# A decoder of two layers: q and k rows by dimension and head, single 16-row loads, and the second feed-forward block in another order

## The chip, the core and the metric

The kernel runs on one core of a Trainium2 chip. Its engines are TensorE (PE, with weight loads shown as PEld), VectorE (DVE), ScalarE (ACT), GpSimd (POOL) and SyncE (SP), which here only issues DMAs. Each engine works through its own instructions in order and waits on semaphores. The metric is the device time of one execution, in microseconds (us). Before the change it is 2433.34 us, the median of three runs (2432.78 to 2435.36).

## What is computed

Six blocks, each added to its input x (4 batches, 1024 tokens, 256 features, float32) and followed by a normalisation to mean 0 and variance 1. Two of them matter here.

The first is causal self-attention with 16 heads of 16 dimensions:

```python
qkv = x @ in_proj_w.T + in_proj_b
scores = jnp.einsum('bqhd,bkhd->bhqk', q, k) * d ** (-0.5)
attn = jax.nn.softmax(jnp.where(mask, -jnp.inf, scores), axis=-1)
x = _layernorm(x + (attn @ v) @ out_proj_w.T + out_proj_b)
```

The last is a feed-forward block of 704 hidden features whose operands are rounded in blocks of 16 to a 4-bit format with a scale per block (fp4):

```python
gate, y = fp4_linear(x, w_gate), fp4_linear(x, w_up)
h = jax.nn.silu(gate) * y
x = _layernorm(x + fp4_linear(h, w_down))
```

Between them lie cross-attention, a feed-forward block, a retention block and an alignment by dynamic time warping. The change does not touch these.

## The kernel before, in words

The stages follow one another with a barrier of all engines after each. Within a stage the order of each engine's work is written out by hand.

`stage_constants` loads the first batch of x, the projection weights w_in (768 x 256) and w_out, the biases, and the other three batches of x, all on SP's queue. The input bias is loaded as single 4-byte elements, one column of 128 per partition. PE waits for the four loads of weights and biases (L209 to L213), turns the weights, eight 128 x 128 transposes for each half of the features, and DVE copies the result to w_inT and w_outT (L222, L223).

`stage_self_attention` works in 16 groups G of four heads, four for each batch b. PE projects q and k so that features stand on partitions. Scores must be as exact as in float32 but PE is fast in bfloat16, so each of q and k is split into three bfloat16 parts: ACT takes the first (`split_high`, L419), DVE the rest (`split_middle`, L498), POOL the second and the third (`split_rest`, L356, L357). `part[kind]` holds them, 64 partitions (4 heads of 16) for each group.

SP then stores the parts to a DRAM tensor parts_d (`store_parts`, L303) and loads them back (`load_stack`, L316) as a stack of 96 rows per head in Qs and Ks, six blocks of 16 rows, so that one matmul over 96 rows sums six products of parts. Some blocks are copies of the same part; these are loads with a broadcast dimension of 3 or 2 in front. Qs and Ks have a slot g for each of the four groups of a batch. Rows of a store in `part` are ordered by head and dimension, those of parts_d by dimension and head:

```python
sp.dma_start(parts_d[...].rearrange("o d h n -> (o h) d n"), part[kind][64 * half:...])
src = src.broadcast_to((times, n * HD0, GH * S))
```

PE computes each group's scores twice. First come 38 pieces (`piece`, L702, with the mask L706), of which DVE takes row maxima (`maxima`, L513). These are split in three, turned, and put in rows 96 to 98 of Qs by a DMA on ACT's queue (`place_maxima`, L466), against rows of ones in Ks. Then `scores` (L719) gives the transposed scores less the maximum, ACT takes the exponent (L453), POOL masks the diagonal blocks (L387) and PE weighs the values. Group 0's pieces come all before its scores. Later pieces of group G run beside the scores of the two groups ahead of it, and the projections of batch b + 1 beside groups 1 and 2 of batch b. POOL sets the rows of ones of Ks in one memset (L378) after its last split of the first batch, and then adds the output bias to x.

`stage_ffn1` runs 32 tiles of 128 tokens as a pipeline of steps n. Each engine works in a step on tiles at several ages, in this order:

- PE: `gate_up(n+1)` (L2429, banks 0 to 3), `turn_h(n-2)` (L2451, L2459), `expand(n+4)` (L2471), `turn_x(n+2)` (L2442), `down(n-2)` (L2481). `turn_x` and the second part of `turn_h` write the same bank, TX.
- ACT: `keep_gate` (silu), `rise` of x and of h (two parts of the rounding), `keep_h` (three copies of the transposed h to hqT), the normalisations, `keep_x`.
- DVE: `multiply` (h = gate * up) first, then the block maxima, statistics, scales and rounding of x(n+2), h(n) and h(n-1). L2600 for h is its last instruction in a step.
- POOL: h(n-1) over its scale (L2676), the rounded h(n-2) times its scale, hq (L2682), and the roots of the normalisations.

## Time and profile before

| | |
|---|---|
| Profiled execution | 2437.24 us |
| Its span, first to last instruction | 2435.5 us |
| PE busy | 1861.6 us (76%) |
| DVE busy | 1628.5 us (67%) |
| ACT busy | 1123.3 us (46%) |
| POOL busy | 606.4 us (25%) |
| DMA | 78.35 MB, mean 32 GB/s |
| Mean granted clock of PE | 0.899 of 2.4 GHz |

The times of instructions come from one execution under the profiler. A line such as L702 is the kernel's line; `banks` is the accumulator memory that PE writes. "Idle before" is the time in which the engine stood before an instruction, with what ended it. SPq and ACTq are those engines' issues of DMAs: their length is that of the issue and not of the transfer. A DMA share of 1 means all 16 DMA engines busy (the sum of packets in flight over 16, so that it can pass 1). A matmul's duration holds its way through the pipeline, so that the next starts before it ends.

### The profile page before, as it was taken

Reading aid. Unit: us, or ns where it says so; the run is one execution under the profiler, and the core shown is the slowest. Engines: PE = TensorE matmul, PEld = TensorE weight load, DVE = VectorE, ACT = ScalarE, POOL = GpSimd, SP = SyncE. Lnnn points to the kernel's source line nnn. Section 1 sums busy time; section 2 is a strip of 40 time slices with the busy share of each in tenths; the row PEclk is TensorE's granted clock in tenths of the full one; section 3 lists DMA queues with packets and bytes.
Section 4 is the critical chain, followed back from the end, with each engine's and each line's share of the span. In section 5 each row is a group of like instructions: output and inputs, shape, how many; then the busy total and the mean of one; then the engine's idle time right before and its main releaser. Section 6 shows DMA issues by size and latency. Waiting matters only on the chain. (4 is left out here: it accounts for less than half of the span.)

```text
span 2435.5 us, 30635 instructions
## 1 busy us (share of the span) xinstructions
PE 1861.6 (76%) x8952; PEld 1075.9 (44%) x8952; DVE 1628.5 (67%) x3869; ACT 1123.3 (46%) x3049; POOL 606.4 (25%) x957
## 2 busy tenths in 40 slices
PE   4698998989985499999668969787876010399997
PEld 2244443444434266666433424564442000266664
DVE  1676776857842267777653968555876688688885
ACT  1165665656662255655323857331115342244443
POOL 4223123132110011112100630241333000155554
PEclk8699999999998799999879989998998555699999
DMA  5303213133002500000100000003002100100000
GB/s 142 90 25 94 54 43 87 29 73 85 2 1 77 164 1 1 0 0 0 40 0 0 0 0 0 1 0 97 1 1 42 29 0 1 33 11 14 16 14 18
DMA packets 55416, 78.35 MB, mean 32 GB/s; under 512 B 19720, under 2 KB 44665, under 8 KB 51577
## 3 DMA queue, kind: packets, MB, share of 16 engines
q1 hardware_dynamic: 52985, 76.42, 11.9%
q8 instruction: 60, 0.98, 0.2%
q10 hardware_dynamic: 2304, 0.40, 0.1%
q14 instruction: 67, 0.55, 0.1%
HBM read 49.31 MB, written 27.10 MB: 31 GB/s over the span
## 5 line engine op out<-in xcount | busy, mean ns | idle before, releaser
L513 DVE TENSOR_REDUCE nm<-banks 128x1 f32<-128x512 f32 (+3 forms) x608 | 369.5, 656 | 177.6 <-PE banks L706 152.5
L453 ACT ACTIVATE PT<-banks 128x512 f32<-128x512 f32 (+3 forms) x768 | 345.4, 493 | 237.2 <-PE banks L719 231.7
L702 PE MATMUL banks<-Ks,Qs 96*128 96x512 bf16 (+3 forms) x768 | 237.9, 341 | 64.4 <-DMA Ks<-parts_d 53.3
L719 PE MATMUL banks<-Qs,Ks 99*128 99x512 bf16 (+3 forms) x768 | 251.0, 333 | 15.0 <-ACT PT L453 10.1
L1136 ACT ACTIVATE Pr<-banks,nmx 128x77 f32<-128x77 f32 x512 | 158.9, 330 | 90.1 <-DVE nmx L1010 87.1
L387 POOL TENSOR_SCALAR_AFFINE_SELECT PT<-PT 128x512 f32<-128x512 f32 x128 | 81.6, 637 | 419.5 <-ACT PT L453 419.5
L1464 PE MATMUL banks<-XT,wguT 128*128 x384 | 168.9, 603 | 18.8 <-DVE XT L1478 11.5
L734 PE MATMUL banks<-PT,V 128*32 128x512 f32 (+3 forms) x1536 | 164.4, 500 | 0.0
L2429 PE MATMUL banks<-wguT,h_xqT 128*128 128x352 f32 x512 | 162.6, 471 | 1.9 <-ACT h_xqT L2513 1.9
L1185 PE MATMUL banks<-G,xnT 128*128 (+2 forms) x384 | 151.8, 520 | 0.9 <-ACT xnT L1145 0.9
L719 PEld LDWEIGHTS banks<-Qs,Ks 99*128 99x128 bf16 x768 | 73.8, 98 | 177.4 <-ACT PT L453 122.5
L1217 PE MATMUL banks<-VW,PrT 128*128 (+3 forms) x640 | 144.9, 381 | 0.0
L702 PEld LDWEIGHTS banks<-Ks,Qs 96*128 96x128 bf16 x768 | 77.6, 101 | 111.3 <-DMA Ks<-parts_d 55.0
L1217 PEld LDWEIGHTS banks<-VW,PrT 128*128 128x128 f32 (+1 forms) x640 | 119.1, 190 | 15.8
L1464 PEld LDWEIGHTS banks<-XT,wguT 128*128 128x128 f32 x384 | 74.2, 194 | 113.0 <-issue 111.1
L2429 PEld LDWEIGHTS banks<-wguT,h_xqT 128*128 128x128 f32 x512 | 96.0, 192 | 60.9 <-issue 11.4
L1136 ACT ACTIVATION_READ_ACCUMULATOR Pr<-banks,nmx 128x1 f32 x512 | 107.2, 209 | 0.0
L706 PE MATMUL banks<-mask_qk,identb 128*128 128x128 bf16 x512 | 105.4, 230 | 0.0
L2471 PE MATMUL banks<-ctx,path 77*128 77x256 bf16 x96 | 16.7, 285 | 113.8 <-PEq L54 110.4
L1642 PE MATMUL banks<-XT,wguT 128*128 128x512 f32 x192 | 84.3, 602 | 21.9 <-PEq L54 21.9
L1099 POOL TENSOR_TENSOR xvar<-xmv,eps 128x1 f32<-128x1 f32 x64 | 12.2, 191 | 351.3 <-DVE xmv L995 199.8
L2481 PE MATMUL banks<-wdT,h_hqT 128*128 128x256 f32 (+1 forms) x384 | 94.9, 389 | 6.3 <-ACT h_hqT L2523 6.3
(349 smaller groups left out, 3894.3 us busy)
## 6 DMA issues: line engine op xcount, KB each, us to landing
parts_d<-part SPq DMA_DIRECT2D x96, 128.0 KB
Qs<-parts_d SPq DMA_DIRECT2D x16, 384.0 KB
Ks<-parts_d SPq DMA_DIRECT2D x16, 384.0 KB
vw_d<-vws SPq DMA_DIRECT2D x32, 154.0 KB
VW<-vw_d SPq DMA_DIRECT2D x4, 1152.0 KB
X<-in_x_dram SPq DMA_DIRECT2D x4, 1024.0 KB, 10.8
Qs<-parts_d SPq DMA_DIRECT2D x16, 256.0 KB
Ks<-parts_d SPq DMA_DIRECT2D x16, 256.0 KB
```

What stands on the lines that cost most here:

```text
L453: act.activation(PT[:, K % 3, h, 0:n], scores_at(G, k, h)[:, 0:n], ACT.Exp, scale=HD0 ** -0.5).then_inc(exp_done, 1)
L513: dve.tensor_reduce(out, a, AX.X, ALU.max, negate=True).then_inc(s_maxed, 1)
L702: mm = pe.matmul(o[:, a * stride:a * stride + k1 - k0], Qs[0:ROWS, G % NG, h, t * P:(t + 1) * P], Ks[0:ROWS, G % NG, h, k0:k1], start=True ...
L706: mm = pe.matmul(o[:, e - P:e], env.identb[:], env.mask_qk[:], start=False, stop=True, skip_group_check=True)
L719: mm = pe.matmul(o[:, 0:q1 - q0], Ks[0:ROWSM, G % NG, h, j * P:(j + 1) * P], Qs[0:ROWSM, G % NG, h, q0:q1], start=True, stop=True)
L734: mm = pe.matmul(psO[32 * h:32 * h + 32, q0 - 512 * c:512], V[:, (G // NG) % 2, j, GH * (G % NG) + h, :], PT[:, K % 3, h, 0:q1 - q0], star ...
L1136: ins = act.activation(Pr[:, u, h * KV:(h + 1) * KV], psS[:, u, k, (h - h0) * KV:(h - h0 + 1) * KV], ACT.Exp, bias=nmx[:, u, h:h + 1], acc ...
L1185: mm = pe.matmul(psS[:, u, k, 0:(h1 - h0) * KV], xnT[:, u, c, :], g, start=c == 0, stop=c == CH - 1)
L1217: mm = pe.matmul(psY[:, 0:D], PrT[0:w, u, c, :], v, start=c == 0, stop=c == KC - 1)
L1464: mm = pe.matmul(ps[:, m, :], env.wguT[:, c, k, m * P:(m + 1) * P], env.XT[:, c, bass.ds(BLK * b, BLK)], start=c == 0, stop=c == CH - 1)
L2429: mm = pe.matmul(ps[:, 2 * k + half, 0:HALF], xqT[:, u, c, :], env.wguT[:, c, k, half * HALF:(half + 1) * HALF], start=c == 0, stop=c == C ...
L2481: mm = pe.matmul(ps[:, Y, 0:D], hqT[0:w, u, c, :], env.wdT[0:w, c, :], start=c == 0, stop=c == M1 - 1)
```

## The change

In `stage_constants` w_in and w_out are loaded first, the bias comes as six rows of 128 on ACT's queue and is turned by PE, and each consumer waits for its own load. DVE's copy of w_inT puts the q and k columns of a group in the order dimension, head. Rows of `part` then have parts_d's order, and a store is 64 whole rows. Stores go half by half with a semaphore for each half, so that the load of a stack waits for its own group's halves. Each copy of a part in a stack is a load of its own, nine per stack in place of six. The ones of Ks are set by DVE for slot 0 and by POOL for the other three, for which PE waits before group 1.

In `stage_ffn1` PE's step becomes `turn_x(n+1)`, `down(n-3)`, `turn_h(n-2)`, `expand(n+4)`, `gate_up(n+1)`. ACT's becomes `keep_x(n+1)`, `keep_h(n-2)`, the rises, the first normalisation, `keep_gate(n+1)`, the last one. DVE's `multiply(n)` comes third, and statistics stand between dependent instructions.

```diff
             @block.sync
             def _(sp):
+                sp.dma_start(w_in[:], A["L0_attn_in_proj_w"].rearrange("(m p) c -> p m c", p=P)).then_inc(in_loaded, 16)
+                sp.dma_start(w_out[:], A["L0_attn_out_proj_w"].rearrange("(m p) c -> p m c", p=P)).then_inc(out_loaded, 16)
                 sp.dma_start(env.X[:, 0:TB, :], A["x"][0].rearrange("(t p) c -> p t c", p=P)).then_inc(env.x_loaded[0], 16)
-                sp.dma_start(w_in[:], A["L0_attn_in_proj_w"].rearrange("(m p) c -> p m c", p=P)).then_inc(loaded, 16)
...
-                with nc.allow_non_contiguous_dma(reason="a bias' column per partition"):
-                    sp.dma_start(env.b_in[:], A["L0_attn_in_proj_b"].rearrange("(m p) -> p m", p=P)).then_inc(loaded, 16)
-                sp.dma_start(env.b_out[:], A["L0_attn_out_proj_b"].partition_broadcast(P)).then_inc(loaded, 16)
+                sp.dma_start(env.b_out[:], A["L0_attn_out_proj_b"].partition_broadcast(P)).then_inc(env.b_out_loaded, 16)
                 for b in range(1, B):
                     sp.dma_start(env.X[:, TB * b:TB * b + TB, :], A["x"][b].rearrange("(t p) c -> p t c", p=P)).then_inc(env.x_loaded[b], 16)
-                sp.wait_ge(loaded, 64)
+
+            @block.scalar
+            def _(act):
+                act.dma_start(bias[:], A["L0_attn_in_proj_b"].rearrange("(m p) -> m p", p=P)).then_inc(bias_loaded, 16)
 
...
             @block.tensor
             def _(pe):
-                pe.wait_ge(loaded, 64)
                 pe.wait_ge(made, 7)
+                pe.wait_ge(in_loaded, 16)
                 for c in range(CH):
-                    for m in range(8):
-                        w = w_in[:, m, c * P:(c + 1) * P] if m < 6 else w_out[:, m - 6, c * P:(c + 1) * P]
-                        mm = pe.transpose(env.ps[:, c * 1024 + m * P:c * 1024 + (m + 1) * P], w, env.ident[:])
+                    for m in range(6):
+                        mm = pe.transpose(env.ps[:, c * 1024 + m * P:c * 1024 + (m + 1) * P], w_in[:, m, c * P:(c + 1) * P], env.ident[:])
+                    mm.then_inc(turned, 1)
+                pe.wait_ge(ordered, 1)
+                for k, rows in enumerate((bias_dh, bias)):
+                    mm = pe.transpose(env.banks[:, 4, 8 * k:8 * k + 6], rows[:], env.ident[0:6, 0:6])
+                mm.then_inc(turned, 1)
+                pe.wait_ge(out_loaded, 16)
+                for c in range(CH):
+                    for m in range(2):
+                        mm = pe.transpose(env.banks[:, 5 + c, m * P:(m + 1) * P], w_out[:, m, c * P:(c + 1) * P], env.ident[:])
                     mm.then_inc(turned, 1)
...
+                dve.wait_ge(bias_loaded, 16)
+                dve.tensor_copy(bias_dh[:].rearrange("m (f d h) -> m f d h", f=2, d=HD0),
+                                bias[:].rearrange("m (f h d) -> m f d h", f=2, h=GH)).then_inc(ordered, 1)
                 for c in range(CH):
                     dve.wait_ge(turned, c + 1)
-                    dve.tensor_copy(env.w_inT[:, c, :], env.ps[:, c * 1024:c * 1024 + 768]).then_inc(kept, 1)
-                    dve.tensor_copy(env.w_outT[:, c, :], env.ps[:, c * 1024 + 768:c * 1024 + 1024]).then_inc(kept, 1)
-                dve.wait_ge(kept, 5)
+                    qk = env.ps[:, c * 1024:c * 1024 + 2 * D]
+                    dve.tensor_copy(env.w_inT[:, c, 0:2 * D].rearrange("p (f d h) -> p f d h", f=8, d=HD0),
+                                    qk.rearrange("p (f h d) -> p f d h", f=8, h=GH)).then_inc(kept, 1)
+                    dve.tensor_copy(env.w_inT[:, c, 2 * D:3 * D], env.ps[:, c * 1024 + 2 * D:c * 1024 + 3 * D]).then_inc(kept, 1)
+                dve.wait_ge(turned, CH + 1)
+                dve.tensor_copy(env.b_in[:, 0:4], env.banks[:, 4, 0:4]).then_inc(kept, 1)
+                dve.tensor_copy(env.b_in[:, 4:6], env.banks[:, 4, 12:14]).then_inc(kept, 1)
+                for c in range(CH):
+                    dve.wait_ge(turned, CH + 1 + c + 1)
+                    dve.tensor_copy(env.w_outT[:, c, :], env.banks[:, 5 + c, 0:D]).then_inc(kept, 1)
+                dve.wait_ge(kept, 1 + 2 * CH + 2 + CH)
...
+        parts_out = [[sem(f"a_parts_out{n}_{half}") for half in range(2)] for n in range(4)]
...
-                    for kind in range(3):
-                        for half in range(2):
+                    for half in range(2):
+                        for kind in range(3):
                             g = 2 * (n // 2) + half
-                            sp.dma_start(parts_d[b:b + 1, g, n % 2, kind].rearrange("o d h n -> (o h) d n"),
-                                         part[kind][64 * half:64 * half + 64, n % 2, :]).then_inc(parts_out[n], 16)
+                            sp.dma_start(parts_d[b:b + 1, g, n % 2, kind].rearrange("o d h n -> (o d h) n"),
+                                         part[kind][64 * half:64 * half + 64, n % 2, :]).then_inc(parts_out[n][half], 16)
...
-                        sp.wait_ge(parts_out[n], 96 * (b + 1))
+                        sp.wait_ge(parts_out[n][g % 2], 48 * (b + 1))
...
                     for qk_no, place, kind, n, times in HM_RUNS + L_RUNS:
-                        src = parts_d[b:b + 1, g, qk_no, kind:kind + n].rearrange("o k d h n -> o (k d) (h n)")
-                        if times > 1:
-                            src = src.broadcast_to((times, n * HD0, GH * S))
-                        sp.dma_start((Qs, Ks)[qk_no][HD0 * place:HD0 * (place + n * times), g, :, :], src).then_inc(stacked[g], 16)
+                        src = parts_d[b:b + 1, g, qk_no, kind:kind + n].rearrange("o k d h n -> (o k d) (h n)")
+                        for at in range(place, place + n * times, n):
+                            sp.dma_start((Qs, Ks)[qk_no][HD0 * at:HD0 * (at + n), g, :, :].rearrange("r h n -> r (h n)"), src).then_inc(stacked[g], 16)
...
                 pool.wait_ge(rest_split, 8)
-                pool.memset(Ks[ROWS:P, :, :, :], 1.0).then_inc(ones_set, 1)
-                pool.wait_ge(ones_set, 3)
-                pool.memset(V[:, 1, :, :, HD0 + 1:32], 0.0).then_inc(ones_set, 1)
-                pool.memset(V[:, 1, :, :, HD0:HD0 + 1], 1.0).then_inc(ones_set, 1)
+                pool.memset(Ks[ROWS:P, 1:NG, :, :], 1.0).then_inc(more_ones, 1)
+                pool.wait_ge(more_ones, 1)
+                pool.memset(V[:, 1, :, :, HD0 + 1:32], 0.0).then_inc(more_ones, 1)
+                pool.memset(V[:, 1, :, :, HD0:HD0 + 1], 1.0).then_inc(more_ones, 1)
                 take_bias(0)
...
+                    if half == 0:
+                        for sent in range(2):
+                            if n >= 2:
+                                act.wait_ge(parts_out[n - 2][sent], 48 * (b + 1))
+                            elif b > 0:
+                                act.wait_ge(parts_out[n + 2][sent], 48 * b)
...
+                dve.memset(Ks[ROWS:P, 0, :, :], 1.0).then_inc(ones_set, 1)
                 for job in FIRST_JOBS[:-1]:
                     keep(job)
...
-                        pe.wait_ge(stacked[G % NG], 96 * (G // NG + 1))
+                        pe.wait_ge(stacked[G % NG], 16 * LOADS * (G // NG + 1))
...
-                pe.wait_ge(ones_set, 5)
+                pe.wait_ge(ones_set, 3)
                 for G in range(GROUPS):
+                    if G == 1:
+                        pe.wait_ge(more_ones, 3)
...
                 def step(n):
                     if exists(n + 1):
-                        gate_up(n + 1)
+                        turn_x(n + 1)
+                    if exists(n - 3):
+                        down(n - 3)
                     if exists(n - 2):
                         turn_h(n - 2)
                     if exists(n + 4):
                         expand(n + 4)
-                    if exists(n + 2):
-                        turn_x(n + 2)
-                    if exists(n - 2):
-                        down(n - 2)
+                    if exists(n + 1):
+                        gate_up(n + 1)
...
                 def step(n):
                     if exists(n + 1):
-                        keep_gate(n + 1)
+                        keep_x(n + 1)
+                    if exists(n - 2):
+                        keep_h(n - 2)
                     if exists(n + 2):
                         act.wait_ge(x_exp, n + 3)
                         rise(xr[:]).then_inc(x_step, 1)
                     if exists(n - 1):
                         act.wait_ge(h_exp, n)
                         rise(hr[:]).then_inc(h_step, 1)
-                    if exists(n - 2):
-                        keep_h(n - 2)
                     if exists(n + 3):
                         first.finish_scaled(act, n + 3, (n + 3) % 2, tile(n + 3), first.r[:, (n + 3) % 2:(n + 3) % 2 + 1, :])
-                    if exists(n + 2):
-                        keep_x(n + 2)
+                    if exists(n + 1):
+                        keep_gate(n + 1)
...
-                    if exists(n):
-                        multiply(n)
                     if has_x:
                         reduce_x(n + 2)
...
                         first.add(dve, n + 3, v, ps[:, E, 0:D], apart=True)
                     if exists(n):
+                        multiply(n)
+                    if has_first:
+                        first.stats(dve, n + 3, v)
+                    if exists(n):
                         reduce_h(n)
                     if has_first:
-                        first.stats(dve, n + 3, v)
+                        first.aggregate(dve, n + 3, v)
+
+                    if has_x or exists(n):
+                        scales(n)
                     if has_final:
                         dve.wait_ge(y_done, n - 2)
                         if later(n - 3, 2):
                             dve.wait_ge(final.fin, n - 4)
                         final.add(dve, n - 3, w, ps[:, Y, 0:D], apart=True)
...
-                    if has_first:
-                        first.aggregate(dve, n + 3, v)
-                    if has_final:
-                        final.stats(dve, n - 3, w)
-
-                    if has_x or exists(n):
-                        scales(n)
-                    if has_final:
-                        final.aggregate(dve, n - 3, w)
                     if has_x:
                         dve.wait_ge(scaled, n + 3)
                         dve.wait_ge(x_quantised, n + 2)
                         dve.tensor_tensor(split(xn[:]), blocks(n + 2), spread(inv[:, n % 2, 0:NX], D), ALU.mult).then_inc(x_unit, 1)
+                    if has_final:
+                        final.stats(dve, n - 3, w)
+                    if has_x:
                         dve.wait_ge(x_unit, n + 3)
                         fp4_exponent(dve, xn[:], xr[:]).then_inc(x_exp, 1)
...
                     if has_x:
                         dve.wait_ge(x_step, n + 3)
                         add_step(xn[:], xr[:], xn[:]).then_inc(x_sum, 1)
+                    if has_final:
+                        final.aggregate(dve, n - 3, w)
+                    if has_x:
                         dve.wait_ge(x_sum, n + 3)
                         take_step(xn[:], xr[:]).then_inc(x_round, 1)
```

## Rows read from the trace of the kernel before

**Rows 1.** Timeline, 0 to 22 us: start us, us, engine line operation, count, idle before.

```profile
1.29 0.57 SPq L183 DMA_DIRECT2D w_in<-in_L_attn_in_proj_w_dram  x1
...
5.99 6.32 SPq L189 DMA_DIRECT2D X<-in_x_dram  x3
...
12.34 1.54 PE L213 MATMUL banks<-ident,w_in 128*128 128x128 f32 x6 [12.34 <-DMA b_out<-n_L_attn_out_proj_b_dram]
...
16.93 0.41 DVE L223 COPY w_outT<-banks 128x256 f32<-128x256 f32 x1
...
18.27 1.28 ACT L409 ACT_TABLE_LOAD   x1 [18.27 <-PEq L54]
```

**Rows 2.** Timeline, 22 to 101 us.

```profile
28.91 9.89 SPq L303 DMA_DIRECT2D parts_d<-part  x12
...
31.31 1.16 POOL L357 TENSOR_TENSOR part<-rest,part 128x512 bf16<-128x512 f32 x1
...
35.56 7.03 PE L626 MATMUL banks<-xT,w_inT 128*128 128x512 f32 x16
...
48.22 1.48 SPq L316 DMA_DIRECT2D Qs<-parts_d  x2
...
72.40 0.29 PE L702 MATMUL banks<-Ks,Qs 96*128 96x128 bf16 x1 [29.82 <-DMA Ks<-parts_d]
...
73.48 21.93 DVE L513 TENSOR_REDUCE nm<-banks 128x4 f32<-128x512 f32 x38 [23.12 <-PE banks L706]
...
100.73 0.59 PE L719 MATMUL banks<-Qs,Ks 99*128 99x512 bf16 x1 [3.77 <-DMA Qs<-nmT]
```

**Rows 3.** Windows: stretch, us, engines' busy us (instructions), PEclk, DMA share, GB/s.

```profile
12.00:18.00 6.00, 3.67 (x16) 3.27 (x16) 2.58 (x4) 0.00 (x0) 0.00 (x0) 1.00 1.09 359
36.00:48.00 12.00, 6.59 (x16) 2.65 (x14) 1.41 (x2) 1.62 (x3) 3.47 (x4) 0.97 0.25 97
52.00:62.00 10.00, 0.00 (x0) 0.00 (x0) 0.00 (x0) 0.00 (x0) 9.86 (x3) 0.50 1.05 155
64.00:72.00 8.00, 0.00 (x0) 0.00 (x0) 0.00 (x0) 0.00 (x0) 7.94 (x4) 0.50 0.20 81
```

**Rows 4.** DMA issues, 0 to 110 us: KB each, median us to landing.

```profile
Qs<-nmT ACTq DMA_DIRECT2D x3, 8.0 KB, 2.3
```

**Rows 5.** The page's costliest groups: busy, mean ns, idle before and its releaser.

```profile
L702 PE MATMUL banks<-Ks,Qs 96*128 96x512 bf16 (+3 forms) x768 | 237.9, 341 | 64.4 <-DMA Ks<-parts_d 53.3
```

**Rows 6.** Windows of the same work in batch 1 (group 2) and in group 0.

```profile
216.33:221.63 5.30, 5.30 (x28) 2.54 (x29) 2.20 (x4) 1.79 (x3) 0.64 (x1) 0.52 0.21 81
128.56:131.51 2.95, 2.95 (x29) 1.61 (x28) 2.71 (x9) 2.35 (x4) 0.23 (x1) 1.00 0.12 50
```

**Rows 7.** Timeline of the second feed-forward block, one period from 2252 us.

```profile
2252.16 0.88 DVE L2600 SCALAR_TENSOR_TENSOR h_h<-h_h,h_hr 128x704 f32<-128x704 f32 x1
...
2254.53 1.39 POOL L2682 TENSOR_TENSOR h_hq<-h_h,h_scale 128x704 f32<-128x704 f32 x1
...
2256.32 5.00 PE L2429 MATMUL banks<-wguT,h_xqT 128*128 128x352 f32 x16
...
2261.15 0.60 PE L2451 MATMUL banks<-ident,h_hq 128*128 128x128 f32 x4
...
2261.81 0.49 PE L2471 MATMUL banks<-ctx,path 77*128 77x256 bf16 x3
...
2262.85 0.41 PE L2442 MATMUL banks<-ident,h_xq 128*128 128x128 f32 x2 [0.55 <-ACT h_hqT L2523]
...
2265.97 5.00 PE L2429 MATMUL banks<-wguT,h_xqT 128*128 128x352 f32 x16
```

**Rows 8.** Window of the block's steady stretch.

```profile
2150.10:2400.00 249.90, 234.99 (x1004) 160.60 (x1005) 211.35 (x514) 113.11 (x259) 143.30 (x256) 1.00 0.04 14
```

**Rows 9.** Timeline of the block's fill, 2128 to 2142 us.

```profile
2130.25 5.00 PE L2429 MATMUL banks<-wguT,h_xqT 128*128 128x352 f32 x16 [0.47 <-ACT h_xqT L2513]
...
2131.58 1.39 POOL L2682 TENSOR_TENSOR h_hq<-h_h,h_scale 128x704 f32<-128x704 f32 x1
```

15 lines of the change are left out of this document (8 added, 7 removed).

## The prediction

> **What bounds the kernel now.** The change touches three stretches, and each has its own limit, so I read the timeline stretch by stretch; the shares of busy time over the whole span say nothing here.
>
> The first is the stage of constants. PE starts its transposes at 12.34 us, and what ends its wait is a load that it needs only later, although the weights of q, k and v are the second transfer of SP's queue. DVE's last copy ends at 17.34, and self-attention starts 0.93 us after it, at 18.27 [rows 1].
>
> The second is the start of self-attention. PE is through with the projections at 42.59 and then waits 29.82 us for the first stack of q and k rows: its stores begin at 28.91, its loads at 48.22, its first use is at 72.40 [rows 2]. The windows say why. While stores run, the DMA engines are busy for 0.25 of 16 at 97 GB/s; a store has 4 heads as its outermost dimension. While loads of all shapes are in flight the share is 1.05 at 155 GB/s, and in the tail, where only the loads with 3 or 2 copies outermost are left, it is 0.20 at 81 GB/s. The loads of x, 128 rows wide, get 1.09 at 359 GB/s [rows 3]. So the outermost count sets how many engines work, and four, three or two of them set the start of attention.
>
> The same wait comes back once in each later batch: PE's pieces waited 53.3 us for these loads in all [rows 5], 29.8 of them in the prologue, so 23.5 us in batches 1 to 3. After the first of these PE is granted 0.52 of its clock (the 1.2 GHz level, after standing idle) for 5.3 us [rows 6].
>
> The third is the second feed-forward block: 32 tiles in a fixed period of 9.66 us (2256.32 to 2265.97). PE is its bound, but with a hole. Six transposes of h take 0.66 us from 2261.15 to 2261.81, 0.11 each; at that pitch the expansion's three matmuls are issued by 2262.14. The transposes of x come at 2262.85, when ACT has emptied the bank that they write. That is 0.71 us in each period [rows 7]. DVE is busy 211.35 of 249.90 us, 8.17 us a period; POOL 5.54, ACT 4.37 [rows 8].
>
> **The change part by part.** The sum is made against the profiled execution, 2437.24 us (span 2435.5). The median of the runs is 2433.34, so 3.9 us come off at the end.
>
> *Constants.* w_in (768 KB) now heads SP's queue, one issue sooner than 1.29, at about 0.8 [rows 1]. A small DMA lands 2.3 us after its issue [rows 4], and 786 kB at 359 GB/s take 2.2 us more [rows 3]: it lands at 5.3 in place of 12.34. From the first transposes to DVE's last copy took 5.0 us [rows 1]. New behind it are two tiny transposes and two tiny copies, and a reordering copy of 512 columns takes the place of the larger part of a plain one. At 0.41 us for 256 columns it cost 0.82 plain; at a stride it may cost that or twice that, and I take 0.4 us for all that is new. The copies end at 10.7, and with 0.95 us the next stage starts at 11.7. [...] Gain 6.6 us (5 to 7).
>
> *Stores and loads of stack 0.* The work before is the same, so the fourth split of part 2, which ended 14.2 us after the stage's start, at 32.47, ends at 25.9 [rows 1, 2]. Twelve issues took 9.89 us, 0.82 each. The three of half 0, for which alone the load now waits, are out at 28.4 and land at 31.0, with 2.3 us and 0.36 us for 131 kB at 359 GB/s. The load moves 192 rows of 8 KB, 1.57 MB: at the 155 GB/s of the window in which 16 engines loaded just such rows, 10.1 us, behind another 2.3 us; nine issues lie beside it. First pieces at 43.4 us. Bounds for the load are 4.4 us at x's 359 GB/s and 19.4 at the tail's 81 GB/s. PE's projections end at 36.0, 7 us before. Gain 29.0 us (17 to 35), the 6.6 us included.
>
> One rule speaks against loads of 16 rows. The Trainium skill, page "SBUF — State Buffer", section "Door 1: The DMA port swizzle", has 16 partitions reach only 4 of the 16 ports, at 104 GB/s, and 32 or 64 reach 8, at 189. By it, as an estimate from that page, seven loads of 16 rows, one of 32 and one of 48 take 12.3 us, and the sum would be 2362 instead of 2360. The window's 155 GB/s lies between those two figures, so the trace leans to it.
>
> What is late next? The 38 maxima on DVE (21.93 us) run as before. Then the row maxima go into Qs by ACT's queue, and PE waited 3.77 us for that [rows 2]. Now the loads of stacks 2 and 3 run just then, where before it was narrow stores. Three transfers, each behind one 8 KB packet per engine (0.85 us at 155 GB/s over 16): 2.5 us more, between 0 and 5. Net 26.5 us.
>
> The other edits of the prologue cost nothing. DVE sets the ones of stack 0 before it has a job; its first comes after the first projection, past the transposes of x. POOL's three quarters of that memset and its additions of the bias have the maxima's 21.93 us as cover; without it PE's second group would wait for them. SP's queue has three more issues per stack, all behind the stack that PE waits for. ACT's waits, now for both halves, end before the projections that it keeps.
>
> *Batches 1 to 3.* In the prologue the way from the last split to the first piece shrinks from 39.9 us (32.47 to 72.40) to 17.5. The later batches need 7.8 of these 22 us, so their wait goes whole: 23.5 us. With it goes the slow stretch: the work that took 5.30 us there took 2.95 in group 0, at full clock [rows 6], 2.35 us, three times 7.05. Against it stands one DVE job of 512 columns per batch that the wait covered, twice the 0.41 us of 256 [rows 1]: 2.4 us in three. Together 28.2 us (21 to 30.6).
>
> *Feed-forward block.* PE's period was gate_up, turn_h, expand, turn_x, down; it becomes turn_x, down, turn_h, expand, gate_up, with turn_h a tile younger. No instruction is added. ACT's copies of h now lie under gate_up, so the 0.71 us go unless something else is late. Call turn_x's start zero. turn_x and down take 3.12 us (2262.85 to 2265.97), so turn_h starts at 3.1 and ACT has its copies 1.70 us later (2261.15 to 2262.85), at 4.8; gate_up runs from 4.1 to 8.95. DVE's step may lead by some 0.5 us, because multiply, third in it, needs the gate_up before. POOL's two multiplications end 2.88 us after DVE's last work on h (2253.04 to 2255.92) [rows 7], so hq is ready at 2.4, and PE wants it at 3.1; before, it had 5.23 us to spare (2255.92 to 2261.15). DVE's wait for ACT's rise of x, which now stands behind those copies, begins after two thirds of its step, at about 5, when ACT is through with them: some tenths lost. DVE's 8.2 us and tenths stay under 8.95. From the fifth gate_up to the last there are 27 periods: 27 × 0.71 = 19.2 us. In the fill, gate_up of the fourth tile began at 2130.25, before the first hq was there at 2132.97 [rows 9]; now it stands behind it and its turn_h. Shorter steps win most of that back: 1 us lost (0 to 2.5). The drain has one step more but the same chain. Gain 18.2 us (0 to 21).
>
> Sum: 26.5 + 28.2 + 18.2 = 72.9; 2437.2 − 72.9 − 3.9 = 2360 us.
>
> **The rivals.**
> *The block gains nothing (2378).* If POOL's hq or ACT's in-order copies cost 0.7 us more than reckoned, the hole only moves. For it: hq's reserve falls from 5.2 to 0.7 us. Against: POOL is busy 5.5 of 9.66 us, and nothing is added to it.
>
> *Stores and loads stay narrow (2408).* Then only 6.6 and 18.2 us remain. For it: no row shows a store in the flattened shape. Against: rows of 16, 32 and 48 ran in the window with a share of 1.05.
>
> *Slower: the block's loop opens (2455).* The copies of h, which wait for PE, which waits for POOL, which waits for the end of DVE's step, now stand in ACT ahead of both rises that DVE needs for its next step. That is a loop of 2.9 + 1.7 us and the last third of DVE's step, some 8 us. It decides when it passes 9.66 + 54.7/27 = 11.7 us, where it has eaten the other gains; at 12.5 the block loses 77 us and the kernel is 22 us slower. For it speaks that three engines hand over in turn; against it that the two multiplications of 1.39 us with their hand-over took 2.88 [rows 7].
>
> **How the numbers follow.** Chances: forecast 0.69, no gain in the block 0.18, narrow 0.09, slower 0.04. The forecast's own range is 2348 (load at x's rate, no more wait for the row maxima, 21 us in the block) to 2372 (load at the tail's rate, 2.5 us more there). With the second case the range is 2342 to 2388; outside lie the narrow and the slower case and 0.05 of the others. From no change this kernel's measurement can tell 0.2%, 4.9 us. Faster 0.94, same 0.02, slower 0.04.
>
> **What would show it.** Right: the first piece (banks from Ks and Qs) at about 43 us, a DMA share near 1 while stores run, no wait for parts_d in later batches, a wait of 4 to 8 us for the row maxima, gate_up every 8.95 us, PE waiting for hq in the fill alone. Wrong: a share of 0.25 in the stores, a first piece after 50 us, a wait left in batches 1 to 3, a period above 9.3 us with PE waiting for POOL.

## The result, and the profile after

The changed kernel takes 2367.46 us (median of four runs, 2365.6 to 2369.14) against 2434.35 us before (four runs): a ratio of 0.9725, 95% interval 0.9709 to 0.9742. The forecast was 2360, its range 2342 to 2388. The change gained 67 us of the 73 reckoned, and the sum hides that one of its terms was short by twelve. Medians and ratios below leave out a run that lies far above the others of its kernel; this happened once, with 2776.96 us in the experiment on DVE's order.

The first view is the timeline of the changed kernel's prologue (start us, us, engine line operation, count, idle before and its releaser). It answers [rows 1, 2].

```profile
5.77 2.79 PE L216 MATMUL banks<-ident,w_in 128*128 128x128 f32 x12 [5.77 <-DMA w_in<-in_L_attn_in_proj_w_dram]
...
11.36 1.28 ACT L434 ACT_TABLE_LOAD   x1 [11.36 <-PEq L54]
...
11.39 3.65 PE L647 MATMUL banks<-ident,X 128*128 128x128 f32 x16 [1.47 <-PEq L54]
...
15.73 9.48 PE L654 MATMUL banks<-xT,w_inT 128*128 128x512 f32 x16 [0.69 <-ACT xT L434]
...
27.62 1.16 POOL L382 TENSOR_TENSOR part<-rest,part 128x512 bf16<-128x512 f32 x1
...
33.73 2.21 SPq L340 DMA_DIRECT2D Qs<-parts_d  x5
...
47.17 0.29 PE L730 MATMUL banks<-Ks,Qs 96*128 96x128 bf16 x1 [8.19 <-DMA Ks<-parts_d]
...
71.93 1.89 ACTq L493 DMA_DIRECT2D Qs<-nmT  x3
86.50 0.58 PE L747 MATMUL banks<-Qs,Ks 99*128 99x512 bf16 x1 [14.86 <-DMA Qs<-nmT]
```

The weights are there at 5.77 where PE waited until 12.34, self-attention starts at 11.36 instead of 18.27, and the first piece runs at 47.17 instead of 72.40. The last line is the surprise: the first scores wait 14.86 us for the row maxima, where they waited 3.77 [rows 2]. Of the 25.2 us that the first piece gained, only 14.2 are left at the first scores (100.73 to 86.50).

Windows of the changed kernel (columns as in [rows 3]) show stores, then loads of stack 0 (from 40 to 42 the end of the load of 32 rows and two of 16, from 42 to 47 for the most part the load of 48 rows), then the stretch in which PE waits for the row maxima.

```profile
26.00:33.00 7.00, 7.00 (x32) 5.80 (x31) 0.72 (x1) 2.39 (x4) 4.59 (x5) 1.00 0.81 188
...
40.00:42.00 2.00, 0.00 (x0) 0.00 (x0) 0.49 (x1) 0.00 (x0) 1.92 (x3) 1.00 1.11 184
42.00:47.00 5.00, 0.00 (x0) 0.00 (x0) 0.00 (x0) 0.00 (x0) 4.94 (x2) 0.74 1.02 131
...
72.00:84.00 12.00, 0.00 (x0) 0.00 (x0) 0.00 (x0) 0.00 (x0) 0.00 (x0) 0.50 1.02 137
```

The stores' share rose from 0.25 to 0.81. In the last row no engine works for 12 us, and the DMA engines are full: they load the end of stack 2 and stack 3, which PE needs last.

PE's waits in the first 700 us (engine, line, what it waited for: us in total, times, longest) answer [rows 5]:

```profile
PE banks L747 <- DMA Qs<-nmT: 14.9, 1, 14.9
...
PE banks L730 <- DMA Ks<-parts_d: 8.2, 1, 8.2
```

One wait for parts_d is left, that of the prologue; before there were four. From the first scores to the last, which holds the later batches, the kernel went from 615.7 us (100.73 to 716.4) to 587.9 (86.50 to 674.4).

In the second feed-forward block the timeline of one period answers [rows 7], and a window of its steady stretch [rows 8]:

```profile
2193.86 4.90 PE L2459 MATMUL banks<-wguT,h_xqT 128*128 128x352 f32 x16
...
2198.60 0.38 PE L2472 MATMUL banks<-ident,h_xq 128*128 128x128 f32 x2
2198.82 2.95 PE L2511 MATMUL banks<-wdT,h_hqT 128*128 128x256 f32 x12
2199.30 1.39 POOL L2714 TENSOR_TENSOR h_hq<-h_h,h_scale 128x704 f32<-128x704 f32 x1
2201.70 0.66 PE L2481 MATMUL banks<-ident,h_hq 128*128 128x128 f32 x4
2202.39 0.60 ACT L2550 ACTIVATE h_hqT<-banks 128x512 f32<-128x512 f32 x1 [2.99 <-PE banks L2481]
2202.41 0.49 PE L2501 MATMUL banks<-ctx,path 77*128 77x256 bf16 x3
...
2202.74 1.64 PE L2459 MATMUL banks<-wguT,h_xqT 128*128 128x352 f32 x5
```

```profile
2105.11:2309.24 204.13, 204.13 (x899) 143.13 (x898) 186.66 (x461) 100.38 (x231) 145.50 (x230) 1.00 0.05 16
```

PE is busy for all of the 204.13 us, without a hole. The period is 8.88 us (2193.86 to 2202.74) instead of 9.66, and hq ends at 2200.69, 1.01 us before PE's transposes.

The account, from the two profiled executions:

| stretch | before, us | after, us | gain | forecast |
|---|---|---|---|---|
| up to the first scores | 100.7 | 86.5 | 14.2 | 26.5 |
| first to last scores | 615.7 | 587.9 | 27.8 | 28.2 |
| last scores to the block's start (same code) | 1380.5 | 1375.5 | 5.0 | 0 |
| the block to the end of the span | 338.6 | 317.5 | 21.1 | 18.2 |
| sum | 2435.5 | 2367.4 | 68.1 | 72.9 |

The 5.0 us of the third row belong to the two executions and not to the change. In the twelve experiments the same stretch took between 1374.7 and 1382.9 us, and the one with the old self-attention, at 1379.3, lies in the middle. Medians take 1.7 us off after (2369.14 to 2367.46), and took 3.9 off in the forecast. No step of the forecast earned these 5.0 us: without them the time would have been 2372 us, still inside the range.

### The profile page after: what moved, and what is told of

It is laid out like the page before. It is cut to its first block and busy times, and to the rows that moved or that the text cites. A ratio compares the mean times of both kernels' runs of the same rounds, so it can differ in the third digit from the quotient of the medians.

```text
span 2367.4 us, 30692 instructions
## 1 busy us (share of the span) xinstructions
PE 1863.1 (79%) x8954; PEld 1080.2 (46%) x8954; DVE 1633.8 (69%) x3875; ACT 1122.2 (47%) x3049; POOL 623.5 (26%) x957
## 5 line engine op out<-in xcount | busy, mean ns | idle before, releaser
L730 PE MATMUL banks<-Ks,Qs 96*128 96x512 bf16 (+3 forms) x768 | 236.7, 339 | 18.8 <-DVE nm L540 10.1
L1494 PE MATMUL banks<-XT,wguT 128*128 x384 | 169.5, 604 | 18.4 <-DVE XT L1508 11.1
L1739 PE MATMUL banks<-wdT,OQ 128*128 128x256 f32 x384 | 90.5, 386 | 12.0 <-DVE OQ L1689 11.3
```

What stands on the lines that cost most here:

```text
L730: mm = pe.matmul(o[:, a * stride:a * stride + k1 - k0], Qs[0:ROWS, G % NG, h, t * P:(t + 1) * P], Ks[0:ROWS, G % NG, h, k0:k1], start=True ...
L1494: mm = pe.matmul(ps[:, m, :], env.wguT[:, c, k, m * P:(m + 1) * P], env.XT[:, c, bass.ds(BLK * b, BLK)], start=c == 0, stop=c == CH - 1)
```

## The experiments

They ran on chips where the kernel before took 2438 to 2444 us; so ratios to before are what is compared. The first group asks about the prologue.

**Hold back the loads of stacks 2 and 3.**

```diff
                 store_parts(0, 3)
+                sp.wait_ge(nm_loaded, 48)
                 load_stack(0, 2)
```

> The changed kernel, but in the first batch SP issues the loads of stacks 2 and 3 only once the row maxima of group 0 have landed. In the changed kernel these three small transfers were issued at 71.93 us and landed at 86.1, and PE waited 14.86 us for them. Theory (backlog): they stand behind every packet of the loads that SP had issued before them, two stacks or about 3 MB. Held back, the loads leave the engines free: the transfers land 2 to 3 us after their issue, the first scores stand at about 75.5 instead of 86.5, and the time falls by 11 us to 2356. Rival 1: the transfers are slow in themselves (4-byte and 256-byte packets from ACT's queue); then the wait stays at 14 us and the time at 2367. Rival 2: the loads held back are late in turn; PE's pieces of group 2, at 114.8 less 11, then wait for stack 2, and part of the 11 us goes again.

Measured: 2359.02 us, ratio 0.9662 (0.9645 to 0.968). The issue and PE's wait in this kernel's timeline:

```profile
69.09 1.90 ACTq L494 DMA_DIRECT2D Qs<-nmT  x3
...
72.36 0.58 PE L748 MATMUL banks<-Qs,Ks 99*128 99x512 bf16 x1 [3.56 <-DMA Qs<-nmT]
```

The first scores stand 3.3 us behind the issue in place of 14.6, and 14.1 us earlier than in the changed kernel's trace, of which 2.8 are an earlier first piece (44.33). So the transfers aren't slow in themselves (rival 1), and in PE's waits no second wait for a stack appears (rival 2): group 2's pieces start at 99.8, and the stack held back had landed at 85.5.

**Hold back stack 3 alone.**

```diff
                 load_stack(0, 2)
+                sp.wait_ge(nm_loaded, 48)
                 load_stack(0, 3)
```

> As the run that holds back stacks 2 and 3, but only the loads of stack 3 wait for the row maxima; stack 2's are issued as in the changed kernel, from 61.34 us on, and landed there from 63.98 to about 75. By the backlog theory the row maxima land right behind the last load of stack 2, at 76 to 77, and PE's wait is 4 to 6 us. By a theory of sharing, in which each small transfer only loses a turn to whatever is in flight, and which asked for 6.3 us with any load in flight, stack 3's loads would not matter, and the wait would stay near 14.9 us.

Measured: one run, 2359.69 us. Row maxima issued at 69.08, first scores at 72.37: the same 3.3 us, and not the 4 to 6 expected. The reason is in the landing times: this prologue ran 2.9 us ahead of the trace from which I had worked, and stack 2 had landed at 69.6, just as the row maxima were issued. So this run didn't test a backlog of stack 2. With no load in flight the wait is short by either theory; the run shows only that without stack 3's loads it is gone.

What decides between backlog and turns are the DMA records of the changed kernel (queue, packets, MB, share of 16 engines; q1 is SP's queue, q10 is ACT's). First the stretch from the issue of the row maxima, 71.9 to 81.6 us, then 81.6 to 87:

```profile
q1 hardware_dynamic: 297, 1.32, 103.1%
```

```profile
q1 hardware_dynamic: 64, 0.33, 42.0%
q10 hardware_dynamic: 144, 0.02, 7.4%
```

For 9.76 us after the issue no packet of the row maxima started, where the kernel before had its first after 1.27; in that time SP's queue ran about 10 rows of 8 KB on each engine. The first started at 81.69, when the last of SP's nine loads was under way. From there the records alternate, some 16 packets of the row maxima (one for each engine) and some 16 rows of SP's, twice over; then SP's rows are out, and the last packet starts at 84.72. So turns are single ones, as the prediction had them, but they come behind a wait that it didn't have. What holds the first packet back no run shows.

Six further traces with nine loads a stack and none held back have 9.0 to 10.2 us from issue to first packet, the one with the wide loads below, where less was left in the queue, 3.12. In these eight the row maxima landed 1.5 to 1.8 us after the last 8 KB packet of the loads that SP had issued before them: 84.58 and 86.36 in the changed kernel, 85.06 and 86.59 in its second trace, 78.05 and 79.76, 82.20 and 83.89, 81.50 and 83.09, 81.86 and 83.48, 81.05 and 82.81 in five further ones, 71.89 and 73.58 with the wide loads. That they come behind everything is no rule, though: with copies outermost, below, the last of them took turns with SP's rows, packet by packet, from 88.55 on and landed at 91.56, and SP's rows ran on to 105.

**Other blocks of a stack, fewer loads.**

```diff
-        HM_RUNS = ((0, 0, 0, 1, 3), (0, 3, 1, 1, 2), (1, 3, 0, 2, 1), (1, 5, 0, 1, 1))
-        L_RUNS = ((0, 5, 2, 1, 1), (1, 0, 0, 3, 1))
+        HM_RUNS = ((0, 0, 0, 3, 1), (0, 3, 0, 2, 1), (0, 5, 0, 1, 1), (1, 0, 0, 2, 1), (1, 2, 0, 2, 1))
+        L_RUNS = ((1, 4, 0, 1, 1), (1, 5, 2, 1, 1))
```

> The changed kernel with the six blocks of a stack in another order, which leaves the six products of parts the same: Qs holds parts 0,1,2,0,1,0 and Ks 0,1,0,1,0,2, so that a stack is 7 loads (one of 48 rows, three of 32, three of 16) in place of 9 (one of 48, one of 32, seven of 16). The bytes are the same. Theory (width): in the changed kernel stretches with 16-row loads alone ran at 123 to 131 GB/s and the one with the wider loads at 184, so that four more of the twelve blocks at 184 save 1.3 us per stack; stack 0 lands 1.3 us sooner and, with four stacks in the queue ahead of the row maxima, the first scores come about 5 us sooner: 2362. Rival: the rate depends on the number of engines alone, which is 16 in all these shapes; then the stack takes as long as before and the time stays at 2367.

Measured: 2358.28 us, ratio 0.9655 (0.9637 to 0.9674). A window over the loads of stack 0, one over those of stack 1 in this kernel and then in the changed one, and this timeline's two waits:

```profile
34.00:41.40 7.40, 2.83 (x7) 0.95 (x5) 2.25 (x3) 1.50 (x3) 7.10 (x8) 0.84 1.06 196
41.50:49.80 8.30, 6.97 (x34) 3.49 (x34) 5.96 (x11) 0.00 (x0) 8.30 (x1) 0.53 0.98 182
```

```profile
45.40:56.80 11.40, 8.82 (x38) 3.54 (x38) 8.56 (x16) 0.00 (x0) 11.34 (x4) 0.65 0.99 133
```

```profile
42.77 0.29 PE L730 MATMUL banks<-Ks,Qs 96*128 96x128 bf16 x1 [5.94 <-DMA Ks<-parts_d]
73.72 0.59 PE L747 MATMUL banks<-Qs,Ks 99*128 99x512 bf16 x1 [6.39 <-DMA Qs<-nmT]
```

The DMA share is the same (0.98 against 0.99) and the rate is 182 GB/s against 133: stack 1 took 8.3 us in place of 11.4 (10.6 to 11.4 in the nine traces with nine loads). From its first issue (32.01) to the first piece a stack took 10.8 us against 13.4 (33.73 to 47.17). Four stacks stand in the queue ahead of the row maxima, and the first scores come at 73.7, where the traces with nine loads a stack have 79.9 to 86.7. The gain is larger than the 5 us expected, since a stack saved 2.7 us and not 1.3.

The theory that each load runs at a rate of its own width isn't shown by this. The windows of 131 and 184 GB/s from which I had it were misread: each engine ends a load with a four-byte write, and by these the load of 48 rows ran from 42.62 to 45.42, and 40 to 42 held the end of the 32-row load and two of 16. By the same writes in stack 1 of the changed kernel, five loads of 16 rows one after another took 1.03 to 1.07 us each (122 to 127 GB/s), the one of 32 rows 1.59 (165), the one of 48 rows 2.75 (143), and the other two of 16 rows 0.67 and 1.20. With the wide order those of 32 rows took 1.16 to 1.29 (203 to 226), the one of 48 rows 2.32 (169), those of 16 rows 0.67 to 0.89. So the loads around it count too. The edit changes the rows per load, the number of loads and how often the same source rows are read in succession; no run separates the three.

By the Trainium skill, page "SBUF — State Buffer", section "Door 1: The DMA port swizzle", 16 partitions get 104 GB/s and 32 get 189, by the number of ports that they reach. The trace agrees in kind for loads of 16 rows one after another (122 to 127) against those of 32 (165 to 226), and not for 16 rows between wider ones (147 to 196). The 155 GB/s of [rows 3], which I preferred, came from a window that mixed the shapes.

**Loads with copies outermost, as before.**

```diff
-                        src = parts_d[b:b + 1, g, qk_no, kind:kind + n].rearrange("o k d h n -> (o k d) (h n)")
-                        for at in range(place, place + n * times, n):
-                            sp.dma_start((Qs, Ks)[qk_no][HD0 * at:HD0 * (at + n), g, :, :].rearrange("r h n -> r (h n)"), src).then_inc(stacked[g], 16)
+                        src = parts_d[b:b + 1, g, qk_no, kind:kind + n].rearrange("o k d h n -> o (k d) (h n)")
+                        if times > 1:
+                            src = src.broadcast_to((times, n * HD0, GH * S))
+                        sp.dma_start((Qs, Ks)[qk_no][HD0 * place:HD0 * (place + n * times), g, :, :], src).then_inc(stacked[g], 16)
```

> The changed kernel with the six loads of a stack as before the change, copies of a part as one load with the number of copies outermost (3 or 2); stores, their semaphores and all else as changed. Theory (outermost count sets the engines): such a stack took 24.2 us from the first issue to the first use before the change, 13.4 after; the first piece comes 10 to 11 us later, at 54 to 58 us, and in batches 1 to 3, whose way from the last split to the first piece grows from 18 to some 29 us against the 32 us that they bear, the stall doesn't return. The row maxima gain some of it back, since these loads leave most engines free: the time is 0 to 10 us above the changed kernel. Rival: the flattened stores alone made the gain; then the first piece stays near 45.

Measured: 2376.75 us, ratio 0.974 (0.9715 to 0.9765), 9 us above the changed kernel of the same group (0.9709); the two intervals overlap a little.

```profile
55.13 0.29 PE L731 MATMUL banks<-Ks,Qs 96*128 96x128 bf16 x1 [18.26 <-DMA Ks<-parts_d]
91.69 0.59 PE L748 MATMUL banks<-Qs,Ks 99*128 99x512 bf16 x1 [12.08 <-DMA Qs<-nmT]
```

A stack takes 23.3 us from its first issue (31.82), as before the change, and the 18.26 us are PE's only wait for parts_d. So the single loads bring their gain in the prologue alone. The stall of the later batches goes with the stores, flattened and counted by half; no run separates these two. The row maxima gained back less than expected: PE still waits 12.08 us for them.

**Keep PE busy from 3 us on.**

```diff
                 pe.wait_ge(made, 7)
+                for _ in range(12):
+                    pe.transpose(env.banks[:, 7, 0:P], env.ident[:], env.ident[:])
                 pe.wait_ge(in_loaded, 16)
```

(and four of the same at the stage's end)

> The changed kernel, with 12 more transposes of the identity on PE, into a bank that nobody reads, from 3.0 us on while it waits for the weights, and 4 more behind its last transposes of that stage. In the changed kernel PE ran its first transposes at 0.213 us each from 5.77 us, and everything up to 20.15 us at that rate (a projection every 0.85 us, then every 0.43); before the change it was at the full rate from 18.3. Theory: PE, started earlier and kept busy, is at the full rate before self-attention begins; the transposes of x take 1.9 us in place of 3.65, the first five projections 2.1 us less, and the first piece comes 3 to 4 us sooner, at 43 to 44 us. The wait for the row maxima, which is set by the loads in the queue, ends about as much sooner, and the time is 2364. Rival: what PE does in that stage doesn't bring the rate forward; the projections turn fast at 20 us again and the time stays at 2367.

Measured: 2369.7 us, ratio 0.971 (0.9689 to 0.973), no difference from the changed kernel. The theory falls in part:

```profile
8.45 0.65 PE L227 MATMUL banks<-ident,w_out 128*128 128x128 f32 x4
8.94 0.60 PE L230 MATMUL banks<-ident 128*128 128x128 f32 x4
11.22 3.60 PE L651 MATMUL banks<-ident,X 128*128 128x128 f32 x16 [1.68 <-PEq L54]
15.51 7.13 PE L658 MATMUL banks<-xT,w_inT 128*128 128x512 f32 x16 [0.69 <-ACT xT L438]
```

A window of the same trace over the transposes of x:

```profile
11.30:14.60 3.30, 3.30 (x16) 3.15 (x16) 2.50 (x1) 2.92 (x4) 0.00 (x0) 0.50 1.10 353
```

The transposes of w_out ran at the full rate (four in 0.65 us; 1.12 in the changed kernel), but after the 1.68 us of the barrier those of x were slow again, at a granted clock of 0.50, the 1.2 GHz level. And the slow stretch is a matter of the single execution, for in another run of the same prologue, with no such transposes (the one with ACT's old order, below), x and the projections were fast from the start:

```profile
11.40 1.94 PE L647 MATMUL banks<-ident,X 128*128 128x128 f32 x16 [1.63 <-PEq L54]
14.78 7.13 PE L654 MATMUL banks<-xT,w_inT 128*128 128x512 f32 x16 [1.43 <-ACT xT L434]
42.99 0.29 PE L730 MATMUL banks<-Ks,Qs 96*128 96x128 bf16 x1 [7.31 <-DMA Ks<-parts_d]
```

The second group asks about the block and about the parts.

**Each part alone.** The changed kernel with the block of before, and the kernel before with the changed block; no other edit.

> The changed kernel with the second feed-forward block as it was before the change. From the two traces that block went from 338.6 us (its first instruction to the end of the span) to 317.5, 21.1 us; self-attention and the constants together ended 40.3 us sooner, and 6.8 us lie in stages between them whose code is the same. Theory: the parts are independent and the 6.8 us belong to the two profiled executions. Then the time is 2367.5 + 21 = 2388.5, and this run's stages between differ from either trace by some us at random. Rival: the 6.8 us come with the change (of the first part); then 2388 still, but the stages between are as short as in the trace of after; or the block's gain hangs on the first part, and the time differs from 2388 by more than 4 us.

> The kernel before the change with the second feed-forward block as changed, nothing else. Theory: 21 us faster than before, 2413, with gate_up every 8.88 us. With the run of the first part alone the two gains sum to the whole gain of 66.9 us. Rival: the block gains the 18.2 us that the prediction reckoned or less, and the rest is owed to the first part.

Measured: 2395.63 us, ratio 0.9817 (0.9801 to 0.9834), and 2418.66 us, ratio 0.991 (0.9893 to 0.9926). The gains of 1.83% and 0.90% add up to 2.73%, the whole being 2.75% by the first runs and 2.91% in a later group. Within these intervals the parts are independent, and the block alone has the period of 8.88 us. The ratio 0.991 is 22 us, between 18 and 26: its interval doesn't tell 21 from the 18.2 of the forecast; the traces do.

**ACT's order as before, PE's and DVE's as changed.**

```diff
                         keep_x(n + 1)
-                    if exists(n - 2):
-                        keep_h(n - 2)
...
                         rise(hr[:]).then_inc(h_step, 1)
+                    if exists(n - 2):
+                        keep_h(n - 2)
```

> The changed kernel with ACT's three copies of the transposed h back behind both roundings (rises), as before the change; PE's and DVE's orders stay as changed. Theory: PE's order alone closed the hole, since what PE does next after turning h, expansion and gate_up, needs nothing of these copies, and they have 5 us until PE's next transposes of x. The copies then end 1.3 us later, still ahead of PE's need, gate_up stays at a period of 8.88 us and the time at 2367 within 2 us. Rival: ACT's order is part of the gain, since the copies come too late for the next transposes of x; then the period grows by up to the 1.4 us of the two roundings, which over 27 periods is up to 38 us.

Measured: 2369.13 us, ratio 0.9716 (0.9692 to 0.9741); the period is 8.88 us. ACT's order has no share in the gain: the copies keep their cover without it.

**DVE's order as before, PE's and ACT's as changed** (the whole step of DVE; its beginning here).

```diff
+                    if exists(n):
+                        multiply(n)
                     if has_x:
                         reduce_x(n + 2)
...
-                    if exists(n):
-                        multiply(n)
```

> The changed kernel with DVE's order in the second feed-forward block as before the change (multiply first, statistics in their old places); PE's and ACT's orders stay as changed. Theory: multiply waits for gate_up, so that with multiply first the two operations that now stand ahead of it, 0.8 us, come behind it, and POOL's hq is later by as much; in the changed kernel hq ended 1.0 us before PE's transposes (2200.69 to 2201.70), so that it is just in time, and the period is 8.9 to 9.1 us: the time 0 to 6 us more than 2367. Rival 1: DVE's order is what bought the gain; then the period is back at 9.66 and the time at 2388. Rival 2: the loop of DVE, POOL, PE and ACT opens, with a period above 9.66.

Measured: 2374.3 us (three runs), ratio 0.9733 (0.9713 to 0.9754). The period is 8.89 us, and its timeline shows where the reserve went:

```profile
2203.03 1.39 POOL L2712 TENSOR_TENSOR h_hq<-h_h,h_scale 128x704 f32<-128x704 f32 x1
...
2204.47 0.66 PE L2481 MATMUL banks<-ident,h_hq 128*128 128x128 f32 x4
```

hq ends at 2204.42, 0.05 us before PE needs it. DVE's order isn't what gained the 0.79 us per period; it is what keeps a reserve of 1.0. That leaves PE's order as the cause; no run had the old order of PE alone, or both other old orders at once.

**hq twice.**

```diff
+                        pool.tensor_tensor(split(hq[:, m % 2, :]), split(h[:, m % 3, :]), spread(scale[:, m % 3, NX:NX + NH], F1),
+                                           ALU.mult).then_inc(h_first, 1)
+                        pool.wait_ge(h_first, m + 1)
                         pool.tensor_tensor(split(hq[:, m % 2, :]), split(h[:, m % 3, :]), spread(scale[:, m % 3, NX:NX + NH], F1),
                                            ALU.mult).then_inc(h_quantised, 1)
```

> The changed kernel with POOL's multiplication for hq done twice in each step of the second feed-forward block, the second being the one that PE waits for: hq is 1.39 us and some tenths later. In the changed kernel it ended 1.0 us ahead of PE's need. Theory (a loop over two steps: PE's gate_up, DVE's step, POOL's hq, PE's transposes of h, gate_up): of the 1.5 us, 1.0 are eaten by the reserve, 0.5 spread over the two steps of the loop, and the period grows by about 0.25 to 9.1 us, 7 us in 27 periods. Rival 1: the reserve is larger than the row shows and the period stays at 8.88. Rival 2, the prediction's slower case: the loop opens, and each period takes the whole delay or more, 9.5 us and above, with which the block's gain is gone.

Measured: 2392.58 us, ratio 0.9814 (0.979 to 0.9838): the block's gain is gone. The period is 9.56 us, 0.69 more. PE's and DVE's waits in 190 us of it:

```profile
PE banks L2482 <- POOL h_hq L2718: 12.4, 20, 1.0
...
DVE h_xn L2627 <- ACT h_xr L2558: 8.4, 10, 0.8
```

My 9.1 us was wrong and rival 2 was nearer. PE waits 0.62 us per period for hq, although the delay exceeds the reserve by only 0.46. The second line shows why the delay doesn't stay in one place: with PE's transposes late, ACT's copies are late, the rounding of x behind them is late, and DVE loses up to 0.8 us in every other step, which makes the next hq later. That this closes the loop is read from the order of the waits; no run took that link away alone.

**Both edits that gained.**

> The changed kernel as it is, timed again beside the others of this group. The chip of the last two groups ran the kernel before in 2442 to 2444 us and not in 2434, so that only ratios carry over: 0.9725 of before by its first runs. First piece between 43 and 47 us, as the eight runs with this prologue had it, and 12 to 15 us from the issue of the row maxima to the first scores.

> Both edits that gained: the blocks of a stack in the order that makes 7 loads, and the loads of stacks 2 and 3 of the first batch held back until the row maxima of group 0 have landed. Theory: the first piece stays at about 42.8, the maxima's 25 us follow, the row maxima are issued at 67.6 and, with no load ahead of them, land so that the first scores stand 3.3 us later, at 70.9, against 73.7 with the wide loads alone and 84 in the changed kernel: 13 us below the changed kernel, 3 below the wide loads alone. Rival: the loads held back are late for group 2, and the 3 us return as a wait of its pieces for the stack.

Measured: the changed kernel 2367.52 us, ratio 0.9709 (0.9687 to 0.9732); with both edits 2356.43 us, ratio 0.9668 (0.9648 to 0.9689).

```profile
42.85 0.29 PE L731 MATMUL banks<-Ks,Qs 96*128 96x128 bf16 x1 [6.27 <-DMA Ks<-parts_d]
71.00 0.59 PE L748 MATMUL banks<-Qs,Ks 99*128 99x512 bf16 x1 [3.58 <-DMA Qs<-nmT]
```

That is 11 us faster than the changed kernel in the same group: its slowest run (2361.37) is below the fastest of the changed one (2363.77), and the two intervals touch by 0.0002. The first scores came at 71.0, as expected. Beyond either edit alone (0.9662, 0.9655, in another group of runs) no further gain is shown: each takes most of the same wait.

## Why the prediction came out as it did

*Constants.* Right: a gain of 6.9 us against 6.6. The lower end of its range, 5, is a term that no run shows: SP had issued its last load of x at 9.91, ahead of DVE's last copy at 10.42.

*Stores and loads of stack 0.* The mechanism is right: the outermost count sets how many engines work (a share of 0.81 in the stores, not quite the one near 1 that was foreseen), and the first piece comes at 47.17, where 43.4 was forecast, between 37 and 55. Of the 3.8 us, 2.9 lie before the stores: the fourth split ended at 28.78 and not at 25.9, because PE ran its transposes of x and its first five projections at half rate in this execution. I had taken "the work before is the same" from [rows 1], in whose trace PE ran the 16 transposes of x at the full rate (1.94 us). The half rate comes and goes with the execution: in the nine traces with this prologue and nine loads a stack the first piece stands at 43.0 to 45.2 us seven times, and at 47.2 and 47.6 in the two of the changed kernel itself. The other 1.0 us is the load, 11.1 us behind the first 2.3 in place of 10.1. By the port rule of the Trainium skill (page "SBUF — State Buffer", section "Door 1: The DMA port swizzle") I had 12.3; the measurement lies between. That the shape of the loads counts, as that rule says and one rate of 155 GB/s doesn't, the run with wide loads bears out.

*Row maxima.* This step failed. I wrote "three transfers, each behind one 8 KB packet per engine: 2.5 us more, between 0 and 5". It was 11.1 us more (14.86 against 3.77), and 9 to 11 in the other traces with these loads. The place was right, the loads of stacks 2 and 3 that now run just then. The term that I had put at nothing is the wait ahead of the first turn. By the DMA records of the two kernels, the first packet of the row maxima started 9.76 us after their issue in place of 1.27, which is 8.5 us of the 11.1; from the first packet to the last went 3.03 us in place of 1.45, 1.6 more, and this is what the 2.5 were for; from the last packet to PE's start went 1.8 in place of 0.8. Holding back the loads took the first packet to 1.28 us behind the issue and the whole wait away, so the loads are the cause; at which point ahead of the engines' turns they hold the transfers up stays open.

The Trainium skill, page "DMA: Bandwidth & Descriptors", section "Queues, rings and completion order", says that an engine takes turns between queues, but drains a whole packet of some 9 to 17 descriptors from one before it goes to the next. An estimate from that page and these loads: 192 rows of 8 KB in 11.6 us on 16 engines are 0.97 us each, so that one such turn is 9 to 16 us. The 9.76 us lie in that range, but the turns that followed were of one row each, so the records don't bear out turns of that length. The prediction's bound of 5 us should have been the whole load in flight.

*Batches 1 to 3.* Right: no wait is left, and 27.8 us against 28.2; the granted clock over the stretch rose from 0.97 to 0.99. The eleven further traces with the new self-attention have 586.8 to 588.8 us between the first and the last scores, the one with the old 619.8. So two executions of the old one differ by 4 us, and the close agreement is in part luck.

*Feed-forward block.* Right in its mechanism and its times: from the start of turn_x, turn_h starts at 3.1 us, ACT has its copies at 4.7, gate_up starts at 4.1; hq had 1.0 us to spare (0.7 forecast), DVE lost 0.2 us to the roundings. The sizes moved a little. The period is 8.88 and not 8.95, since gate_up takes 4.90 us and not 5.00. The last three periods take 8.55:

```profile
2309.24 4.90 PE L2459 MATMUL banks<-wguT,h_xqT 128*128 128x352 f32 x16
2317.79 4.90 PE L2459 MATMUL banks<-wguT,h_xqT 128*128 128x352 f32 x16
2326.34 4.90 PE L2459 MATMUL banks<-wguT,h_xqT 128*128 128x352 f32 x16
```

There the expansion has run out, which takes 0.33 us off PE's step. Before the change these three periods were 9.66 us like the others: the hole took up what the expansion left, as it must if it is a wait for ACT. Together 22.2 us in 27 periods (19.2 forecast). Against it the fill lost 2.8 us (33.29 to 36.11 from the first to the fifth gate_up; 1 forecast, with a bound of 2.5, so beyond it), and the drain gained 1.7 (34.2 to 32.5; 0 forecast).

*The sum.* The gain was 12.3 us short up to the first scores and 0.4 in the batches, and 2.9 over in the block; the scatter in unchanged stages gave 5.0, the medians took 2.2: 7 us less than forecast. The rival "the block gains nothing" came true only when hq was made 1.5 us later. That kernel also shows how near the slower rival's loop lies, although it stays far from the 11.7 us per tile at which the whole change would have lost.

## What to carry to other kernels

A small transfer on the critical path should be costed behind the bulk loads that are in flight when it is issued, even on another engine's queue; if a bulk load isn't needed at once, hold it back until the small one has landed. A DMA's rate hangs on two things that the profile shows apart: its outermost count sets the share of engines that are busy, and at the same share the rate still changes with the shape of the loads, so that 16-row loads are worth merging. In a pipeline over several engines a hole closed by reordering leaves a reserve that one should measure: here a hand-over had 1.0 us to spare, and a delay of 1.5 there took the whole gain.

## What the runs showed of the hardware that was not expected

- At the same DMA share, 0.98 to 0.99, a stack of 1.57 MB took 11.4 us as nine loads, seven of them of 16 rows (133 GB/s), and 8.3 us as seven loads, three of 16 rows (182 GB/s).
- Three transfers of 8 KB, issued on ACT's queue with some 1.6 MB of SP's loads in flight, started their first packet 9.0 to 10.2 us after the issue, against 1.3 us with no load in flight. From then on an engine ran one of their packets and one 8 KB row of SP's in turn.
- At the program's start the same instructions of PE ran at half rate in some executions and at full rate in others (16 transposes of x in 1.94 or up to 3.65 us, 16 projections in 7.13 or up to 9.64). In the changed kernel the page's granted clock reads 1.00 there all the same, since the trace's clock records begin only at 20.5 us, so that durations are the safer sign. With twelve transposes ahead, in one trace, the full rate was there for w_out (0.65 us for four, 0.96 to 1.12 in the eleven others) and gone after a pause of 1.68 us; in four other traces w_out ran slowly and x, after a pause of 1.47 to 1.63 us, at the full rate.
